# An RWKV block and a gated feed-forward: squares moved between engines, x + x1 added by GpSimd, the projection stage by pairs of blocks

**Profile.** How to read it: one execution, slowest core, us unless ns; L and a number is a source line. 1 busy time by engine, 2 the same in 40 slices (tenths; PEclk the granted TensorE clock), 3 DMA queues, 4 the chain that set the end, 5 groups by cost and what they waited for, 6 DMA issues and landing times.

```text
span 2771.3 us, 46674 instructions; the slowest of 8 cores (2742.6 to 2771.3 us)
## 1 busy us (share of the span) xinstructions
PE 2552.6 (92%) x16756; PEld 1674.8 (60%) x16896; DVE 1307.4 (47%) x1936; ACT 867.0 (31%) x1268; POOL 226.0 (8%) x633
## 2 busy tenths in 40 slices
PE   4689996599999999998999999999999999999998
PEld 2344442276767767775444444677777777777775
DVE  4488885478787878341434344322222222222222
ACT  5355651366666666552000000111111111111110
POOL 2011211111111111100000000000000000000000
PEclk8999998799999999999999999999999999999999
DMA  9956557855565655756898987811111111111110
GB/s 186 213 185 209 212 188 191 191 174 200 169 205 180 196 185 190 181 126 159 242 252 243 252 247 231 198 31 57 49 41 39 39 39 39 39 46 47 57 37 31
DMA packets 276597, 401.57 MB, mean 145 GB/s; under 512 B 51088, under 2 KB 153488, under 8 KB 276368
## 3 DMA queue, kind: packets, MB, share of 16 engines
q1 hardware_dynamic: 210384, 253.85, 29.6%
q0 software_dynamic: 25088, 46.14, 11.1%
q10 hardware_dynamic: 40896, 98.58, 10.1%
HBM read 276.87 MB, written 159.38 MB: 157 GB/s over the span
## 4 chain that ended last, share of the span: by engine, by line
PE 72%; DMA 13%; DVE 5%; issue 4%; ACT 4%; ACTq 1%; SPq 0%; DVEq 0%; POOL 0%; POOLq 0%
PE psum L1237 24%; PE psum L798 13%; PE psum L1251 12%; PE psum L1109 12%; DMA arena<-fk_d 4%; DMA w_d<-arena 4%; PE psum L815 4%; PE psum L837 2%; PE psum L460 2%; DMA arena<-w_d 2%; DMA arena<-x 1%; DMA fk_d<-arena 1%; PE psum L1098 1%; DVE arena L253 1%; DVE arena L475 1%
## 5 line engine op out<-in xcount | busy, mean ns | idle before, releaser
L1237 PE MATMUL psum<-arena 128*128 128x256 bf16 x6144 | 675.7, 273 | 4.1 <-DVE arena L1140 4.1
L1237 PEld LDWEIGHTS psum<-arena 128*128 128x128 bf16 x6144 | 602.3, 98 | 78.4 <-issue 4.5
L798 PE MATMUL psum<-arena 128*128 128x256 bf16 x4096 | 482.0, 280 | 37.1 <-ACT arena L972 35.1
L798 PEld LDWEIGHTS psum<-arena 128*128 128x128 bf16 x4096 | 409.9, 100 | 99.7 <-issue 40.6
L1109 PE MATMUL psum<-arena 128*128 128x512 bf16 x1882 | 422.4, 385 | 23.8 <-DMA arena<-fk_d 21.8
L460 PE MATMUL psum<-arena 128*128 128x512 bf16 x1501 | 348.0, 386 | 41.0 <-DVE arena L475 16.7
L1263 ACT ACTIVATE arena<-psum 128x512 bf16<-128x512 f32 x192 | 114.6, 597 | 842.6 <-PE psum L1237 842.6
L1269 DVE SCALAR_TENSOR_TENSOR arena<-psum,arena 128x512 bf16<-128x512 f32 x192 | 132.8, 692 | 506.7 <-PE psum L1237 506.7
L1109 PEld LDWEIGHTS psum<-arena 128*128 128x128 bf16 x1920 | 189.3, 99 | 256.9 <-issue 37.3
L1251 PE MATMUL psum<-arena 128*128 128x512 bf16 x1504 | 329.8, 379 | 1.7
L460 PEld LDWEIGHTS psum<-arena 128*128 128x128 bf16 x1536 | 151.0, 99 | 218.2 <-issue 55.4
(11 more groups left out here) (94 smaller groups left out, 1955.5 us busy)
## 6 DMA issues: line engine op xcount, KB each, us to landing
w_d<-arena SPq DMA_DIRECT2D x192, 256.0 KB, 2.8
arena<-w_d SPq DMA_DIRECT2D x64, 768.0 KB, 6.5
arena<-x SPq DMA_DIRECT2D x68, 512.0 KB, 9.9
fk_d<-arena ACTq DMA_DIRECT2D x128, 256.0 KB, 5.5
arena<-fk_d SPq DMA_DIRECT2D x32, 1024.0 KB, 10.4
x_tm<-arena ACTq DMA_DIRECT2D x32, 512.0 KB, 3.0
arena<-x_tm SPq DMA_DIRECT2D x32, 512.0 KB, 11.2
y_tm<-arena ACTq DMA_DIRECT2D x32, 512.0 KB, 6.9
```

The costliest lines, as they stand in the source:

```text
L798: ins = e.matmul(fkb[2 * (g % 2) + j // 2][:, :, j % 2, :], fwk_sb[g][:, kc, j * 128:j * 128 + 128], mk2[i % 2][:, kc, :], start=(kc == 0) ...
L1237: ins = e.matmul(bank[2 * (n % 2) + w][:, 256 * j:256 * j + 256], (wg_sb, wu_sb)[w][:, kc, hc * 128:hc * 128 + 128], yf[i % 2][:, kc, :], ...
```

**Old kernel.**

| | us |
|---|---|
| median of 3 runs (2755.70 to 2758.86) | 2755.74 |
| the profiled execution's own time | 2772.83 |
| its span on core 2, the slowest | 2771.3 |
| TensorE matmul busy | 2552.6 (92%) |
| VectorE busy | 1307.4 (47%) |
| ScalarE busy | 867.0 (31%) |
| GpSimd busy | 226.0 (8%) |

**Computes.**

```python
k, v, r = (mix(layer_norm(x), tm) @ w for tm, w in ((tmk, wk), (tmv, wv), (tmr, wr)))
out = wkv(exp(time_decay), time_first, k, v)      # a recurrence along the tokens
x1 = x + (out * sigmoid(r)) @ wo
fk, fr = mix(layer_norm(x1), ftmk) @ fwk, mix(layer_norm(x1), ftmr) @ fwr
y = x1 + sigmoid(fr) * (square(relu(fk)) @ fwv)
y1 = _layernorm(x + y)
h = silu(y1 @ wg.T / 127) * (y1 @ wu.T / 127)
result = _layernorm(y1 + h @ wd.T / 127)
# mix(a, m) = a * m + shift(a) * (1 - m), shift moves by one token
```

**Patch.** Stage A goes by pairs of blocks: two k products, then two v products; the maximum, the product with v, the difference of tokens and exp(-r) are one instruction per pair, and each store takes two blocks. The k and v buffers of a chunk's last two pairs and first use serve exp(-r) in turn, so each has room for a pair. The chunk's running bound is kept with its sign turned and made by VectorE in one instruction per chunk. The first unit of a chunk is loaded, scanned and made a ratio at the end of the chunk in front. In the key stage ScalarE squares groups 1, 3 and 7 and no longer 0, 2 and 7; its relu of group 0 moves ahead of the second block's sums, and VectorE's squares move with it. x gets its own two buffers, GpSimd adds x1 to it, and x + x1 is stored where x1 was; the value stage loads that sum and not x1 and x. The staging of sigmoid(fr) moves to where one eighth of fwv is put, so that eighth is loaded, and used, last.

```diff
-    x1t = [f32v(X0 + 2568 + 1024 * j, 1024) for j in range(3)]
...
+    xin = [f32v(X0 + 2568 + 1024 * j, 1024) for j in range(2)]
+    x1t = [f32v(X0 + 4616 + 1024 * j, 1024) for j in range(2)]
...
+    d2s, dvs, ers = stg[0:2], stg[2:4], [stg[0], stg[2], stg[1], stg[3]]
...
+    def pair_banks(n):
+        return ps[:, n % 6:n % 6 + 2, :]
...
+    def a_store(e, i, p, plane, tile):
+        return e.dma_start(w_d[i, 2 * p:2 * p + 2, :, plane, :].rearrange("b p t -> p b t"), tile)
...
+                e.wait_ge(A_d2, 8 * i + 2 * p + 2)
...
+                e.wait_ge(A_dv, 4 * i + p + 1)
+                a_store(e, i, p, 1, dvs[p % 2]).then_inc(A_ov[p % 2], 16)
+                if p == 1 and i >= 1:
                     w_store(e, u)
             if i == NA - 1:
                 c_first_loads(e)
...
-                if oc == 1 and i == NA - 1:
+            for p in range(4):
...
+                a_store(e, i, p, 2, ers[p]).then_inc(A_oe[p], 16)
...
+                if i < NA - 1:
+                    if p == 1:
+                        w_load(e, a_unit(i + 1))
+                    elif p == 2:
+                        if i >= 1:
+                            w_store(e, u + 1)
+                        w_load(e, a_unit(i + 1) + 1)
         w_store(e, 14)
...
+            for m in range(2 * DC):
+                p, w, oc = m // 4, "kv"[m % 4 // 2], 2 * (m // 4) + m % 2
+                if i == 0 and m % 2 == 0 and oc % 4 == 0:
+                    e.wait_ge(w_in[w][oc // 4], 16)
+                if m == 2:
+                    e.wait_ge(A_mv, 8 * i + 8)
+                a_product(e, i, w, oc, 24 * i + m)
+                if i < NA - 1 and m >= 8:
+                    a_transpose(e, i + 1, m - 8)
...
+    def a_delta(e, i, d):
...
+        e.wait_ge(A_ev, 8 * i + 2 * d + 2)
...
+        e.scalar_tensor_tensor(dn[:, 2 * d:2 * d + 2, :], xn[:, 2 * d:2 * d + 2, 1:513], 1.0,
+                               xn[:, 2 * d:2 * d + 2, 0:512], ALU.mult, ALU.subtract
+                               ).then_inc(A_dn, 2)
...
+    def a_shift(e, i, p):
+        c, n = slice(2 * p, 2 * p + 2), 4 * i + p
+        e.wait_ge(A_mm, 24 * i + 4 * p + 2)
+        e.reduce_max(mx2[i % 2][:, c], pair_banks(24 * i + 4 * p), AX.X).then_inc(A_km, 1)
+        if p == 0 and i >= 1:
+            e.wait_ge(A_bm, i)
...
+    def a_times_v(e, i, p):
+        n = 4 * i + p
+        e.wait_ge(A_mm, 24 * i + 4 * p + 4)
+        e.wait_ge(A_d2, 8 * i + 2 * p + 2)
+        if p >= 2:
+            e.wait_ge(A_ov[p % 2], 16 * (2 * i + 1))
+        elif i >= 1:
+            e.wait_ge(A_oe[2 * p + 1], 16 * i)
+        e.scalar_tensor_tensor(dvs[p % 2], pair_banks(24 * i + 4 * p + 2), 1.0, d2s[p % 2],
                                ALU.mult, ALU.mult).then_inc(A_dv, 1)
...
+            u, more, w = a_unit(i), i < NA - 1, i >= 1
+            a_shift(e, i, 0)
+            for dc in range(4):
+                a_mix(e, i, dc, "r", A_mr)
+            a_times_v(e, i, 0)
+            a_shift(e, i, 1)
+            for dc in range(4, 8):
+                a_mix(e, i, dc, "r", A_mr)
+            if w:
+                w_y(e, u)
+            a_times_v(e, i, 1)
+            if w:
+                w_scan(e, u + 1)
+            a_shift(e, i, 2)
+            if more:
+                a_delta(e, i + 1, 0)
+            a_times_v(e, i, 2)
+            if w:
+                w_ratio(e, u + 1)
+            a_shift(e, i, 3)
+            a_bound(e, i)
+            if more:
+                a_delta(e, i + 1, 1)
+                a_delta(e, i + 1, 2)
+            a_times_v(e, i, 3)
...
+                a_delta(e, i + 1, 3)
                 for dc in range(DC):
                     a_mix(e, i + 1, dc, "k", A_mk)
-                if i >= 1:
+                if w:
                     w_y(e, u + 1)
                 for dc in range(DC):
                     a_mix(e, i + 1, dc, "v", A_mv)
+                w_scan(e, a_unit(i + 1))
+                w_ratio(e, a_unit(i + 1))
             else:
                 c_x1(e, 0)
...
+    def a_exp_k(e, i, oc):
+        p = oc // 2
+        e.wait_ge(A_nm, 4 * i + p + 1)
+        if p >= 2:
+            e.wait_ge(A_dv, 4 * i + p - 1)
+            e.wait_ge(A_o2[p % 2], 16 * (2 * i + 1))
+        elif i >= 1:
+            e.wait_ge(A_oe[2 * p], 16 * i)
+        e.activation(d2s[p % 2][:, oc % 2, :], bank[(24 * i + 4 * p + oc % 2) % 6], AF.Exp,
+                     bias=nM2[i % 2][:, oc:oc + 1]).then_inc(A_d2, 1)
+    def a_exp_r(e, i, p):
+        e.wait_ge(A_mm, 24 * i + 16 + 2 * p + 2)
+        e.wait_ge((A_o2 + A_ov)[(0, 2, 1, 3)[p]], 16 * (2 * i + 2))
+        if p % 2 == 0:
+            e.wait_ge(A_dv, 4 * i + 4)
+        e.activation(ers[p], pair_banks(24 * i + 16 + 2 * p), AF.Exp, scale=-1.0
+                     ).then_inc(A_er, 1)
...
+            more = i < NA - 1
+            a_exp_k(e, i, 0)
+            a_exp_k(e, i, 1)
+            if more:
+                a_apply(e, i + 1, 0)
+                a_apply(e, i + 1, 1)
+            if i >= 1:
+                w_recip(e, u)
+            a_exp_k(e, i, 2)
+            a_exp_k(e, i, 3)
+            if more:
+                a_apply(e, i + 1, 2)
+                a_apply(e, i + 1, 3)
...
-    ACT_SQ = (0, 2, 7)
...
     def c_x_load(e, k):
-        if k >= 3:
-            e.wait_ge(C_ap, k - 2)
-            e.wait_ge(C_so[k % 3], 16 * (k // 3))
-        e.dma_start(x1t[k % 3], x_h[128 * k:128 * k + 128, :]).then_inc(C_x[k % 3], 16)
+        if k >= 2:
+            e.wait_ge(C_so[k % 2], 16 * (k // 2))
+        e.dma_start(xin[k % 2], x_h[128 * k:128 * k + 128, :]).then_inc(C_x[k % 2], 16)
...
+    def c_xs_store(e, k):
+        e.wait_ge(C_xs, k + 1)
+        e.dma_start(xs_tm[128 * k:128 * k + 128, :], xin[k % 2]).then_inc(C_so[k % 2], 16)
+    def c_xs(e, k):
         e.wait_ge(C_x1, 2 * k + 2)
-        e.dma_start(x1_tm[128 * k:128 * k + 128, :], x1t[k % 3]).then_inc(C_so[k % 3], 16)
+        e.tensor_tensor(xin[k % 2], xin[k % 2], x1t[k % 2], ALU.add).then_inc(C_xs, 1)
...
+        for q in range(2):
+            e.wait_ge(C_ro[q], 16 * NC)
+        fwv_load(e, 2)
...
             k, oh = 2 * i + g // 2, g % 2
             o = slice(oh * 512, oh * 512 + 512)
             if oh == 0:
-                e.wait_ge(C_x[k % 3], 16 * (k // 3 + 1))
+                e.wait_ge(C_x[k % 2], 16 * (k // 2 + 1))
+                if k >= 2:
+                    e.wait_ge(C_ap, k - 1)
+                    e.wait_ge(C_xs, k - 1)
             e.wait_ge(C_wo, 4 * i + g + 1)
-            e.scalar_tensor_tensor(x1t[k % 3][:, o], out_bank(i, g // 2, oh), 1.0, x1t[k % 3][:, o], ALU.mult,
-                                   ALU.add).then_inc(C_x1, 1)
+            e.scalar_tensor_tensor(x1t[k % 2][:, o], out_bank(i, g // 2, oh), 1.0,
+                                   xin[k % 2][:, o], ALU.mult, ALU.add).then_inc(C_x1, 1)
...
             if w:
                 w_scan(e, v + 1)
+            c_relu2(e, i, 0)
+            if w:
                 w_ratio(e, v + 1)
                 w_y(e, v)
-            c_relu2(e, i, 1)
+            c_relu2(e, i, 2)
             if w:
                 w_scan(e, v + 2)
-            c_relu2(e, i, 3)
-            if w:
                 w_y(e, v + 1)
                 w_ratio(e, v + 2)
...
                 c_sums(e, i + 1, 0)
             if w:
                 w_recip(e, v)
+            c_relu(e, i, 0)
             if more:
                 c_sums(e, i + 1, 1)
-            c_relu(e, i, 0)
             c_relu(e, i, 1)
             if more:
                 c_apply(e, i + 1, 0)
                 c_apply(e, i + 1, 1)
+                c_xs_store(e, 2 * i + 2)
+                c_xs_store(e, 2 * i + 3)
             c_relu(e, i, 2)
             if w:
                 w_recip(e, v + 1)
...
+    P_ORDER = (0, 1, 3, 4, 5, 6, 7, 2)
...
             s, r = q % 2, slice(128 * q, 128 * q + 128)
             if q >= 2:
-                e.wait_ge(P_v, 6 * (q - 1))
...
+            e.dma_start(sq[s], xs_tm[r, :]).then_inc(P_s[s], 16)
             e.dma_start(sfq[s], sfr_tm[r, :]).then_inc(P_r[s], 16)
-            if q >= 2:
-                e.wait_ge(P_to[s], 16 * (q // 2))
-                e.wait_ge(P_ev, q - 1)
-            e.dma_start(y1q[s], x_h[r, :]).then_inc(P_x[s], 16)
...
+            if q >= 2:
+                e.wait_ge(P_to[s], 16 * (q // 2))
+                e.wait_ge(P_ev, q - 1)
+            elif q == 0:
+                e.wait_ge(C_ap, 2 * NC)
             for oh in range(2):
                 o = slice(oh * 512, oh * 512 + 512)
```

More of the change, by code:

```diff
@@ L58, in build @@
     y1_bf = dram("y1_bf", [T, D], BF16)
-    COLS = 52224
+    COLS = 52992
     sb = stack.enter_context(nc.sbuf_tensor("arena", [128, COLS], F32))
@@ L90, in build @@
     st2 = [f32v(256 + 16 * j, 16) for j in range(2)]
-    mx2, B2, nM2 = ([f32v(288 + 16 * a + 8 * j, 8) for j in range(2)] for a in range(3))
+    mx2, nB2, nM2 = ([f32v(288 + 16 * a + 8 * j, 8) for j in range(2)] for a in range(3))
     fM = f32v(336, NA, DC)
     cab = f32v(400, DC, 2)
```

(191 more changed lines are left out.)

42 lines of the change are left out of this document (11 added, 31 removed).

**Estimate beforehand.** TensorE was taken to bound every stage, with its idle time and the lower clock after it to be won. The terms 33 + 18 + 15 - 6 made 60 us less: 2695 us predicted, range 2660 to 2740.

**Outcome.** The kernel needs nearly the same time, 0.48% more.

The changed kernel takes 2769.88 us (median of 6 runs, 2766.43 to 2995.53; some executions, as the longest here, ran at a lower granted clock on one die, and every ratio below leaves them out), beside 2758.16 us for the kernel before (median of 6 runs). The ratio is 1.0048, with an interval of 1.0034 to 1.0063: it is slower by half a per cent, where 60 us less was predicted.

A forecast was written before the change was run, and what follows sets the result against it.

The forecast's parts named there:

- GpSimd's additions of x and x1 lie off the path: Key stage: GpSimd's new additions were said to lie off the path, with no term in the sum.
- the squares: Key stage: freeing group 0's square from ScalarE's queue wins 33 of some 58 us of TensorE waits and slow clock.
- the projection stage: Projection stage: pairs, four pair buffers and earlier starts save 2.5 us in each of 7 chunks, 18 us.
- late loads of x and fwv: Third x block loaded only after a store, one eighth of fwv loaded last: plus 6 us.
- The value stage: Value stage: one 512 KB load per block goes, with a wait in the queue issuing fk loads; 15 us less.
- the strongest way to the other side: Late x and fwv loads stall both stage changes 20 us each, squares only move the wait; near 2770 us; slower 0.07.

**Why the prediction was wrong.**

**The main cause: GpSimd's addition holds VectorE.** 60 us less were predicted, and the kernel became about 12 us longer. The step that failed is one short sentence: GpSimd's additions of x and x1 lie off the path. Their cost was put at nothing, with no reason given. There are two additions per key chunk. VectorE's scans (the recurrence) and the second part of the ratio made of them have two operands in SBUF, and where they came due during an addition they ended only after it: the ratio's part took 2.66 us instead of 0.69, and two scans 4.45 us instead of 2.35. That is 4.1 us per chunk, and right behind it in VectorE's order stands the square of group 0, the first of a chunk's eight groups of fk products, for which TensorE waits. The key stage grew from 735.7 to 768.2 us. With the addition cut to two columns and nothing else changed, the key stage took 725.5 us and the whole kernel 0.9894 of the time before (interval 0.9870 to 0.9918), against 1.0048 with the addition whole. So the additions cost about 1.5%, 43 us, and without them the change is a gain of 29 us.

The hold goes both ways, and not every VectorE instruction takes part. Over the eight cores, the 192 additions that began while a scan or a part of a ratio was running took 3.13 to 3.27 us, and the 64 others 2.34 to 2.37 us. VectorE's own additions for x1, which read one operand from PSUM and one from SBUF, started during one of GpSimd's additions 33 times and took 0.69 us each time, as elsewhere.

The Trainium skill has this on the page "SBUF — State Buffer", section "SBUF: two separate sides": the port pair that VectorE and GpSimd share is "an exclusive lock, not a bandwidth split", held for a whole instruction, and a VectorE operation with two SBUF inputs falls under it against a GpSimd operation that reads SBUF. The trace agrees: the held instructions ended 0.5 to 1.1 us after the addition, and those with a PSUM operand were not held.

**The rest of the 60 us.** Even with the addition cut, 29 us came and not 60. By stages, as means of the cores, the first fk product then came 4 us earlier than before the change, the key stage was 10 us shorter and the value stage 16 us. So two further terms were over-sized, that of the squares and that of the projection stage.

**The squares: right in direction, over-sized.** The prediction took 33 us for freeing group 0's square from ScalarE's queue. Where the addition is cut, a chunk with scans takes 46.1 us instead of the 47.6 us before; over the 11 periods between such chunks that is 17 us. The order was tight, as counted, but one wait was left out: in a chunk with the addition cut TensorE still waits 0.2 us ahead of group 2's products, for the square of group 0, and 1.5 us ahead of group 4's, for that of group 2. Ahead of the latter square ScalarE waits 1.4 us for the layer norm's factors, which GpSimd makes; in the kernel before that wait was 0.2 to 0.3 us. With the squares put back and the addition kept the key stage took 778.2 us, 10 us more, though the whole times (1.0055 and 1.0048) do not differ.

**The first key chunk: named, and larger than taken.** From the first fk product to the first fr product the cores took 37.9 us on average before, 47.5 us after, and 43.1 us with the addition cut. The prediction allowed 6 us for late loads of x and fwv together. TensorE waits in this chunk for the square of group 0, 2.5 to 9.2 us before and 10.5 to 20.5 us after. The square's new place is not the reason: with the squares put back the chunk still took 47.5 us. The square follows VectorE's first scan of the chunk, which waits for a unit's load in the kernel before too. The first fk product came 14.4 us earlier, that scan only 9.5 us earlier, and behind it VectorE waits another 1.1 to 2.1 us for x. So about 5 us of what the projection stage had gained were handed back here; this is read from the traces, and no run isolates it. Of the fwv eighth that is loaded last, the list of waits shows none.

**The projection stage: the mechanism did not come.** 2.5 us less in each of seven chunks, 18 us in all, were predicted. The first fk product came 14.4 us earlier in the changed kernel's trace, but only 4 to 12 us earlier in three other runs with the same code of this stage. A chunk in the steady part did not get 2.5 us shorter: as means of the cores it was 50.5 us before and 50.3 after (the 48.9 us that the prediction started from was a short one), on core 1 49.5 and 50.7. TensorE's waits on core 1 from 150 to 400 us went from 16.5 us, 7.1 of them for ScalarE's normalisation of the next x, to 20.3 us: 14.5 for that normalisation, now behind the pairs' exponentials, and 5.8 for the first pair's exponential. Putting the first unit's scan back into its own chunk removed only the latter. What came earlier lies at the two ends: on core 0 the r products of the second chunk started at 158.2 us before and 149.4 after, and the first transposes of the key stage waited 11.9 us for exp(-r) before and 3.8 us after.

**The value stage: right.** 15 us were predicted and 15.6 us came, as a mean of the cores; the waits for fk loads fell from 17.8 to 6.7 us per core, with one 512 KB load per block gone. No run isolates the load.

**A number that fits by luck.** As the strongest way to the other side the prediction named a time near 2770 us, and 2769.88 us came. Its reasons, late loads that stall each change of stage by 20 us and squares that save nothing, did not: the first key chunk grew by 10 us, of which 1 to 2 us are a wait for x, the value stage lost nothing, and the moved squares saved time. The terms it named also add up to about 2763 us (2755.7 - 18 - 15 + 40).

**What to carry to other kernels.**

An engine with 8% busy time is not free to take work. Before elementwise work is given to GpSimd, list what VectorE does in those microseconds. Here every VectorE operation with two SBUF operands that came due during GpSimd's instruction lasted until that instruction had ended, and those with a PSUM operand did not. If such an operation stands ahead of something that TensorE waits for, the whole overlap goes onto the path. After a change that moves work between engines, compare the longest duration of each unchanged group as well as its median: a scan of 1212 ns at the median and 3320 ns at the longest pointed to the cause.

**What the runs showed that was not expected.**

Against the kernel before, the gain with the addition cut lies more in the clock than in shorter waiting. From 792 to 888 us on core 4 (span, busy time of TensorE, weight loads, VectorE, ScalarE, GpSimd with instructions, then granted clock, DMA share and GB/s), the kernel before, the changed one, and the one with the addition cut:

```profile
792.00:888.00 96.00, 90.46 (x668) 67.62 (x672) 74.45 (x106) 62.46 (x87) 11.50 (x34) 0.96 0.56 188
```

```profile
792.00:888.00 96.00, 88.42 (x640) 65.53 (x645) 79.16 (x104) 58.89 (x84) 24.98 (x36) 0.95 0.56 186
```

```profile
792.00:888.00 96.00, 92.36 (x715) 70.22 (x717) 79.03 (x115) 65.52 (x94) 15.77 (x36) 1.00 0.63 204
```

From 600 to 1060 us TensorE waited 23.6 us for squares before and 19.9 us with the addition cut, almost the same; but the waits went from 10 of up to 2.6 us to 20 of up to 1.8 us, and the granted clock from 0.96 to 1.00 of its 2.4 GHz level, so that an fk product took 273 ns and not 282. Timeline of TensorE, the 64 products behind such a wait (in brackets), in the kernel before, in the changed one and with the addition cut:

```profile
888.34 8.81 PE L798 MATMUL psum<-arena 128*128 128x256 bf16 x64 [2.31 <-ACT arena L972]
```

```profile
944.40 8.81 PE L835 MATMUL psum<-arena 128*128 128x256 bf16 x64 [3.30 <-DVE arena L915]
```

```profile
865.37 7.15 PE L836 MATMUL psum<-arena 128*128 128x256 bf16 x64 [0.23 <-DVE arena L916]
```

In the 8.8 us behind the wait of 3.30 us the granted clock was 0.81, so partly at the 1.2 GHz level; behind the wait of 0.23 us it was 1.00.
